# Comparison operands moved to PSUM, and spline messages summed by a second, u-weighted one-hot

## The chip, the cores and the metric

The kernel runs on one core of one Trainium2 chip. The metric is the device time of one execution in microseconds, the median of three runs. The profile is one more execution of the same program.

## What is computed

A graph of 6250 nodes with 64 features and 200000 edges (`src`, `dst`, sorted by `dst`) goes through four residual layers, each followed by a layer norm over the features.

```
x = LN(x + L0(x))   # attention over edges with 64 edge features, softmax over dst, sum, linear, relu
x = LN(x + L1(x))   # two dot-product attention convolutions, 4 heads, elu between
x = LN(x + L2(x))   # two spline convolutions, relu after each
x = LN(x + L3(x))   # h = (x @ W.T) * node_vec; sum of h over the edges of each node, plus its own row
# spline convolution, K = 2, u in [0, 1):
Z = einsum('ni,kio->nko', x, W)
msg = (1 - u) * Z[src, 0] + u * Z[src, 1]
out = segment_sum(msg, dst) / max(cnt, 1) + x @ lw + b      # cnt: edges of each dst
# the last layer sums the other way round: rows h[dst] are added at src
```

## The kernel before

**The work.** Edges are laid out in steps of 128, each of which touches one block of 128 destination nodes; 1611 such steps (rounded up to 1616) make 202 chunks of CH = 8 steps. A super-step is 128 steps, 16 chunks; there are 13, the last with 10 chunks. Five passes go over all edges: "ef" (the layer with edge features), "dot" twice, "spline" twice. A last loop over the 202 chunks is the layer L3.

**Gathers.** For each pass a projection writes a table of node rows to HBM (tab0 65 floats wide, tab64 64, tab128 128). In the pass GpSimd's queue issues, for every step, one indirect DMA that gathers 128 rows by the indices in idxb (lines 518 to 530, the DMA at line 524), eight to a chunk. Chunks land in slots in `ring`, and in attention passes also in `linN` and `hN`: 16 slots (SLOTS) for ef and dot, 4 for spline (USE, line 289). SP's queue loads the indices of a chunk (load_idx, line 408) once the slot that they will fill has been read: it waits for r_dve (VectorE has read it) and in dot passes for r_act (ScalarE has copied it). In the attention passes SP also loads, two chunks ahead, the destination numbers relative to the block, broadcast over the partitions (relrow, line 422).

**Attention passes** (attention, line 1131, on VectorE; super_step, line 760, on TensorE). A super-step has a first half, in which for each chunk VectorE builds a one-hot over the nodes (one_hot_nodes, line 1091), TensorE multiplies it with the nodes' own rows, and VectorE forms scores with the gathered rows (scores, line 1105); then the softmax with its running maxima; then a second half, in which for each chunk VectorE builds a one-hot over the edges (one_hot_edges, line 1097), multiplies the rows by the softmax weights (lines 1223 to 1227: one product in ef, four in dot) and TensorE adds the result into PSUM (add_chunk, line 735). Gathers of the next super-step go on during the softmax and the second half.

**Spline passes** (linear, line 1246). Per chunk: the one-hot over the edges, two products of the gathered rows with 1-u (invC) and u (uC), their sum into msg (lines 1254 to 1261), and TensorE's eight matmuls of one-hot and message (65 columns, the last a column of ones that counts the edges), the same add_chunk. Two records of the trace make one float32 matmul. one_hot and message have two buffers, freed by TensorE (b_free).

**Last layer** (keys, line 1327). Rows h[dst] are made by a one-hot over the nodes; rows of one step that go to the same source node are summed first by TensorE with a matrix of equal keys (line 1335, the keys of the edges as a row against keyC as a column); a product with a triangle (tri, line 1341) and a maximum find the edges whose key has occurred before, and these are sent to a spare row. GpSimd then issues for each step one indirect DMA that adds 128 rows to one of 16 tables in HBM (line 542). The index of a chunk is written (line 1350) once the scatters of two chunks before have landed.

**Names.** `iotaF` is a ramp 0 to 127 along the free axis, `iotaP` the partition's number, `relC` the edges' destination relative to the block in column form, `acc` PSUM's seven banks of sums, `sm` the eighth bank. `linN`, `hN`, `xN` are node arrays. `project` (lines 704 and 1053) multiplies the nodes by the weights; evac_spline (line 1070) copies the result out of PSUM, and SP writes it to the table (line 394).

**What orders the work.** Each engine's instructions stand in program order in its own queue; semaphores join them. VectorE's order in an attention pass is one_hot_nodes of the next chunk, then the scores of this one; in a spline pass one-hot, two products, sum.

## Time and profile before

| | |
|---|---|
| median of three runs | 15038.59 us |
| the three runs | 15032.0, 15038.59, 15050.99 us |
| span of the profiled execution | 15013.8 us |
| busy: TensorE / VectorE / ScalarE / GpSimd | 8143.6 / 5527.0 / 988.4 / 11103.7 us |
| granted TensorE clock, mean | 0.512 |
| mean DMA rate over the span | 58 GB/s |

The profiled execution is 24.8 us (0.17%) below the median; what lies around the span isn't in the trace. GpSimd (POOL) issues the indirect DMAs, and its busy time is the making of them, not the transfer. DVE is VectorE, PE TensorE's matmuls, PEld its weight loads, ACT ScalarE, SP the queue for plain DMAs. A duration of an instruction is from its start to its end; "idle before <- X" is the idle time of its engine ahead of it and what ended it.

### The profile page before, as it was taken

How to read it: one execution, taken by the hardware profiler on the slowest of the kernel's cores; microseconds unless marked ns; L12 is line 12 of the kernel's file. 1: busy time of each engine (PE TensorE's matmuls, PEld its weight loads, DVE VectorE, ACT ScalarE, POOL GpSimd, SP SyncE). 2: the span in 40 equal slices, each digit the busy share in tenths (PEclk: the TensorE clock that was granted, in tenths of full speed). 3: DMA queues.
4: the chain of work that ended last, by engine and by line, in shares of the span. 5: the costliest groups of instructions: out<-in, count | busy, mean ns of one | idle time of the engine just before them, and what ended most of it. 6: DMA issues, size and time to landing. Idle time of an engine off the chain costs nothing.

```text
span 15013.8 us, 155978 instructions
## 1 busy us (share of the span) xinstructions
PE 8143.6 (54%) x36062; PEld 7485.6 (50%) x36063; DVE 5527.0 (37%) x10201; ACT 988.4 (7%) x2824; POOL 11103.7 (74%) x9743
## 2 busy tenths in 40 slices
PE   3988886666666566666433333433333444444442
PEld 3777776566656556666433333333333444444442
DVE  2333333444445344444422222322222333333333
ACT  1111111000000000000000000000000000000000
POOL 4777773777776677777477777577777588888885
PEclk5555555555555555555555555555555555555555
DMA  4333331122221222222111111111111344444444
GB/s 135 70 70 74 77 77 37 43 50 50 49 48 35 50 47 46 46 46 48 41 50 50 50 50 50 47 50 50 50 50 50 57 68 70 68 69 69 68 70 109
DMA packets 950561, 874.97 MB, mean 58 GB/s; under 512 B 565876, under 2 KB 686786, under 8 KB 946364
## 3 DMA queue, kind: packets, MB, share of 16 engines
q0 software_dynamic: 492512, 427.63, 17.8%
q1 hardware_dynamic: 457947, 446.42, 10.3%
q14 instruction: 92, 0.75, 0.0%
q8 instruction: 10, 0.16, 0.0%
HBM read 778.23 MB, written 95.05 MB: 58 GB/s over the span
## 4 chain that ended last, share of the span: by engine, by line
POOL 68%; issue 21%; PE 4%; DMA 3%; DVE 2%; SPq 0%; POOLq 0%; ACT 0%; DVEq 0%; ACTq 0%
POOL ring L524 39%; POOL sums L542 14%; POOL linN L524 11%; POOL hN L524 3%; DMA sums<-ring,idxb 2%; PE acc L742 2%; PE acc L716 1%; PE acc L709 0%; DMA big<-sums 0%; PE acc L778 0%; PE acc L783 0%; DMA relrow<-rel_d 0%; POOL big L511 0%; DVE hN L1362 0%; PE acc L732 0%
## 5 line engine op out<-in xcount | busy, mean ns | idle before, releaser
L524 POOL DMA_INDIRECT ring<-tab,idxb x5728 | 6195.4, 1082 | 2434.0 <-issue 1744.1
L742 PE MATMUL acc<-msg,hot 128*128 128x65 f32 (+1 forms) x16160 | 3429.9, 408 | 2879.6 <-DVE msg L1261 2840.1
L742 PEld LDWEIGHTS acc<-msg,hot 128*128 128x128 f32 x16160 | 3337.5, 319 | 2995.6 <-issue 2995.4
L542 POOL DMA_INDIRECT sums<-ring,idxb x1616 | 2588.9, 1602 | 603.8 <-issue 439.6
L524 POOL DMA_INDIRECT linN<-tab,idxb x1776 | 1728.0, 973 | 541.3 <-issue 541.3
L783 PE MATMUL acc<-dstN,hot 128*128 x6464 | 1452.0, 423 | 857.0 <-DVE hot L1094 856.1
L783 PEld LDWEIGHTS acc<-dstN,hot 128*128 128x128 f32 x6464 | 1400.8, 331 | 924.3 <-issue 923.6
L849 PE MATMUL acc<-dstN,hot 128*128 x3232 | 741.5, 424 | 1639.9 <-DVE hot L1094 1639.9
L849 PEld LDWEIGHTS acc<-dstN,hot 128*128 128x128 f32 x3232 | 704.7, 331 | 1676.7 <-issue 1676.7
L1100 DVE TENSOR_TENSOR hot<-iotaF,relC 128x1024 f32<-128x1024 f32 x1010 | 1234.1, 1222 | 675.9 <-PE acc L742 651.6
L1254 DVE TENSOR_TENSOR msg<-ring,invC 128x512 f32<-128x512 f32 x404 | 279.7, 692 | 3039.3 <-DMA ring<-tab,idxb 3039.3
L778 PE MATMUL acc<-rhsE,efs 64*128 64x65 f32 x3232 | 1104.5, 442 | 185.8 <-DVE S L1115 70.1
L1094 DVE TENSOR_SCALAR hot<-relrow,iotaP 128x1024 f32<-128x1024 bf16 (+1 forms) x808 | 564.1, 702 | 1208.3 <-DMA relrow<-rel_d 1154.4
L778 PEld LDWEIGHTS acc<-rhsE,efs 64*128 64x128 f32 x3232 | 800.5, 306 | 221.0 <-issue 124.5
L1350 DVE CAST idxb<-Fm 128x8 int32<-128x8 f32 x202 | 38.2, 189 | 1950.8 <-DMA sums<-ring,idxb 1950.8
L860 PE MATMUL acc<-ring,big 128*128 128x64 f32 x3232 | 731.3, 421 | 0.0
L860 PEld LDWEIGHTS acc<-ring,big 128*128 128x128 f32 x3232 | 713.6, 333 | 0.0
L524 POOL DMA_INDIRECT hN<-tab,idxb x576 | 546.5, 949 | 175.5 <-issue 175.5
L1225 DVE TENSOR_TENSOR msg<-big,S 128x128 f32 (+1 forms) x1818 | 497.3, 328 | 0.0
L604 ACT COPY efs<-efs 64x128 f32 (+1 forms) x1616 | 341.3, 292 | 1601.1 <-DVEq L1117 1446.2
L1122 DVE SCALAR_TENSOR_TENSOR Fm<-acc,linN 128x512 f32<-128x512 f32 x148 | 102.1, 690 | 619.0 <-DMA linN<-tab,idxb 588.4
L779 PE MATMUL acc<-dstN,hot 128*128 x1616 | 303.4, 188 | 0.0
(234 smaller groups left out, 5046.4 us busy)
## 6 DMA issues: line engine op xcount, KB each, us to landing
relrow<-rel_d SPq DMA_DIRECT2D x808, 256.0 KB
ring<-keyR_d SPq DMA_DIRECT2D x202, 512.0 KB, 4.7
ring<-tab,idxb POOLq DMA_INDIRECT x5728, 2.5
efs<-eft_dram SPq DMA_DIRECT2D x202, 256.0 KB
linN<-tab,idxb POOLq DMA_INDIRECT x1776
sums<-ring,idxb POOLq DMA_INDIRECT x1616, 3.2
sums<-linN SPq DMA_DIRECT2D x16, 1568.0 KB, 17.5
big<-sums SPq DMA_DIRECT2D x16, 1568.0 KB, 7.0
```

Source lines behind the costliest of these rows:

```text
L524: pool.indirect_dma_start(slot(kind, j)[:, r, :], None, table, bass.IndirectOffsetOnAxis(ap=idxb[:, j, r:r + 1], axis=0)).then_inc(g_row[j ...
L542: pool.indirect_dma_start(sums_d[j * CH + r], bass.IndirectOffsetOnAxis(ap=idxb[:, j, r:r + 1], axis=0), sums_out[:, j, r * D:(r + 1) * D] ...
L604: ins = A.copy(ef[:, j % 2, r, :], efRF[:, j % 2, ds(at[r], P)])
L742: ins = T.matmul(accF[:, ds(at[r], cols)], hot[:, j % 2, r * P:(r + 1) * P], rhs(r), start=False, stop=False)
L778: T.matmul(d[:, 0:65], ef[:, j, st, :], rhsE[:, :], start=True, stop=True)
L779: ins = T.matmul(d[:, 65:68], hotB[:, j, st * P:(st + 1) * P], dstB[:, ds(o * 2, 3)], start=True, stop=True)
L783: ins = T.matmul(d, hot[:, j % 2, st * P:(st + 1) * P], dstN[:, ds(o, D)], start=True, stop=True)
L849: ins = T.matmul(acc[:, j, r * D:(r + 1) * D], hot[:, j, r * P:(r + 1) * P], dstN[:, ds(o, D)], start=True, stop=True)
L860: ins = T.matmul(acc[:, 2 + j, r * D:(r + 1) * D], same[:, j, r * P:(r + 1) * P], h_edge[:, j, r * D:(r + 1) * D], start=True, stop=True)
L1094: V.tensor_scalar(to[:, j % 2, :], relrow[:, j % 2, :], iotaP[:, 0:1], None, ALU.is_equal).then_inc(hot_rdy, 1)
L1100: V.tensor_tensor(hot[:, j % 2, :].rearrange("p (s n) -> p s n", n=P), iotaF[:, :].unsqueeze(1).to_broadcast([P, CH, P]), relC[:, ds(k0, C ...
L1225: ins = V.tensor_tensor(msg[:, j, :, q * w:(q + 1) * w], b[:, :, q * w:(q + 1) * w], ex[:, :, q:q + 1].to_broadcast([P, CH, w]), ALU.mult)
```

## The change

Three constants are copied once into the free part of PSUM's eighth bank: the ramp (iotaQ), the partition number (iotaC) and the triangle (triP). The one-hots over nodes and edges and the triangle product read them from there, and the one-hot over nodes becomes a TENSOR_TENSOR with iotaC broadcast where it was a TENSOR_SCALAR. In the last layer the keys in column form are copied into PSUM (keyP) and read from there. The spline table's row gets 129 floats: Z0, a one, and Z1 - Z0 (the weights are subtracted once at the start). VectorE no longer touches the gathered rows of the spline passes; it makes a second one-hot whose ones are u (hotU, in the space of efs), eight instructions for a chunk, and TensorE multiplies the first one-hot with Z0 and the one, and the second with Z1 - Z0, into the same sums. The gather slots of the spline passes are given back by TensorE (b_free). The matmuls of the attention passes are as before.

```diff
@@ -43,6 +43,8 @@
...
 TABLES = 2 * CH
+SW = 2 * D + 1
+USE_L = 4
 assert LAST % 2 == 0 and GROUPS * GB == BLOCKS and GB * AC <= BANK
@@ -126,6 +128,7 @@
...
         efR = efs[D:P, :, :, :]
+        hotU = efs[:, :, :, :].rearrange("p a s e -> p a (s e)")
         idxb = sb("idxb", [P, SLOTS, CH], i32)
@@ -203,9 +205,18 @@
...
-        acc = ctx.enter_context(nc.psum_tensor("acc", [P, GROUPS, BANK], f32))
-        accF = acc[:, :, :].rearrange("p a b -> p (a b)")
-        sm = ctx.enter_context(nc.psum_tensor("sm", [P, BANK], f32))
+        ps = ctx.enter_context(nc.psum_tensor("ps", [P, GROUPS + 1, BANK], f32))
+        psF = ps[:, :, :].rearrange("p a b -> p (a b)")
+        acc = ps[:, 0:GROUPS, :]
+        accF = psF[:, 0:GROUPS * BANK]
+        sm = ps[:, GROUPS, :]
+
+        iotaQ = sm[:, P:2 * P]
+        triP = sm[:, 2 * P:3 * P]
+        iotaC = sm[:, 3 * P:3 * P + 1]
+
+        keyP = psF[:, 4 * BANK:4 * BANK + STEPS]
+        assert STEPS - 3 * BANK <= P
@@ -285,8 +296,8 @@
...
         TABS = [tab0, tab64[0], tab64[1], tab128[0], tab128[1]]
-        WIDTH = {"ef": 65, "dot": D, "spline": 2 * D}
-        USE = {"ef": SLOTS, "dot": SLOTS, "spline": 4}
+        WIDTH = {"ef": 65, "dot": D, "spline": SW}
+        USE = {"ef": SLOTS, "dot": SLOTS, "spline": USE_L}
         hotB = hot[:, :, 0:CH * P // 2].bitcast(bf16)
@@ -382,7 +393,7 @@
...
             rel = [Tally() for _ in range(2)]
-            free = {"r_dve": Tally(SLOTS), "r_act": Tally(SLOTS)}
+            free = {"r_dve": Tally(SLOTS), "r_act": Tally(SLOTS), "b_free": Tally(2 + 3 * CHUNKS)}
             dots = Tally()
@@ -399,7 +410,7 @@
...
                 relse = {"ef": [("r_dve", r_dve)], "dot": [("r_dve", r_dve), ("r_act", r_act)],
-                         "spline": [("r_dve", r_dve)]}[kind]
+                         "spline": [("b_free", b_free)]}[kind]
                 use = USE[kind]
@@ -732,16 +743,28 @@
...
-            def add_chunk(k0, j, rhs, cols, needs_msg):
+            def add_chunk(k0, j, cols):
...
                 pe.wait_ge(hot_rdy, t_hot.next())
-                if needs_msg:
-                    pe.wait_ge(msg_rdy, t_msg.next())
+                pe.wait_ge(msg_rdy, t_msg.next())
                 for r in range(CH):
-                    ins = T.matmul(accF[:, ds(at[r], cols)], hot[:, j % 2, r * P:(r + 1) * P], rhs(r),
+                    ins = T.matmul(accF[:, ds(at[r], cols)], hot[:, j, r * P:(r + 1) * P], msg[:, j, r, 0:cols],
                                    start=False, stop=False)
-                return ins
+                ins.then_inc(b_free, 1)
+
+            def add_rows(k0, j):
+
+                at = offsets(k0)
+                z = slot("spline", j)
+                pe.wait_ge(hot_rdy, t_hot.next())
+                pe.wait_ge(g_row[j], rows[j].next(CH * 16))
+                for r in range(CH):
+                    e = slice(r * P, (r + 1) * P)
+                    T.matmul(accF[:, ds(at[r], D + 1)], hot[:, j % 2, e], z[:, r, 0:D + 1], start=False, stop=False)
+                    ins = T.matmul(accF[:, ds(at[r], D)], hotU[:, j % 2, e], z[:, r, D + 1:SW],
+                                   start=False, stop=False)
+                ins.then_inc(b_free, 1)
@@ -828,12 +850,16 @@
...
                     super_step(SUPERS - 1, LAST)
+                    for j in range(SLOTS):
+                        rows[j].next((SUPERS - (j >= LAST)) * CH * 16)
                 else:
+                    use = USE[kind]
                     open_acc()
-                    with loop(pe, CHUNKS // 2, [(t_hot, 2), (t_msg, 2)]) as i:
-                        for j in range(2):
-                            add_chunk((i * 2 + j) * CH, j, lambda r: msg[:, j, r, 0:65], 65,
-                                      True).then_inc(b_free, 1)
+                    with loop(pe, CHUNKS // use, [(t_hot, use)] + [(rows[j], CH * 16) for j in range(use)]) as i:
+                        for j in range(use):
+                            add_rows(i * (use * CH) + j * CH, j)
+                    for j in range(CHUNKS % use):
+                        add_rows((CHUNKS // use * use + j) * CH, j)
                     close_acc()
@@ -1005,7 +1031,12 @@
...
                 v.sem_inc(s, k)
+            v.wait_ge(i_trc, 4 * ngr + 1)
+            V.tensor_copy(iotaQ, iotaF[:, :])
+            V.tensor_scalar(triP, iotaF[:, :], iotaP[:, 0:1], None, ALU.is_lt)
+            link(V.tensor_copy(iotaC, iotaP[:, :]))
             v.wait_ge(i_w, 16 * W_LOADS)
+            link(V.tensor_tensor(rhs2[:, :, D:2 * D], rhs2[:, :, D:2 * D], rhs2[:, :, 0:D], ALU.subtract))
@@ -1070,14 +1101,17 @@
...
                     lin = linN[:, ds(g * (GB * D) + lo * D, n * D)]
-                    st = big[:, ds(g * (GB * 2 * D) + lo * 2 * D, n * 2 * D)]
+                    st = big[:, ds(g * (GB * SW) + lo * SW, n * SW)]
                     if n == 6:
                         o4 = o.rearrange("p a (b w) -> p a b w", w=3 * D)
+                        s4 = st.rearrange("p (a b w) -> p a b w", b=2, w=SW)
                         V.tensor_copy(lin.rearrange("p (a b w) -> p a b w", b=2, w=D), o4[:, :, :, 2 * D:])
-                        V.tensor_copy(st.rearrange("p (a b w) -> p a b w", b=2, w=2 * D), o4[:, :, :, 0:2 * D])
+                        V.tensor_copy(s4[:, :, :, 0:D], o4[:, :, :, 0:D])
+                        V.tensor_copy(s4[:, :, :, D + 1:SW], o4[:, :, :, D:2 * D])
                     else:
                         V.tensor_copy(lin, o[:, 0, 2 * D:])
-                        ins = V.tensor_copy(st, o[:, 0, 0:2 * D])
+                        V.tensor_copy(st[:, 0:D], o[:, 0, 0:D])
+                        ins = V.tensor_copy(st[:, D + 1:SW], o[:, 0, D:2 * D])
                 return ins
@@ -1091,14 +1125,14 @@
...
                 v.wait_ge(l_rel[j % 2], relT[j % 2].next(16))
-                V.tensor_scalar(to[:, j % 2, :], relrow[:, j % 2, :], iotaP[:, 0:1], None,
+                V.tensor_tensor(to[:, j % 2, :], relrow[:, j % 2, :], iotaC.to_broadcast([P, CH * P]),
                                 ALU.is_equal).then_inc(hot_rdy, 1)
...
                 V.tensor_tensor(hot[:, j % 2, :].rearrange("p (s n) -> p s n", n=P),
-                                iotaF[:, :].unsqueeze(1).to_broadcast([P, CH, P]),
+                                iotaQ.unsqueeze(1).to_broadcast([P, CH, P]),
                                 relC[:, ds(k0, CH)].unsqueeze(2).to_broadcast([P, CH, P]),
@@ -1243,25 +1277,20 @@
...
-            def linear(kind, li):
+            def linear(kind):
                 use = USE[kind]
...
                 def chunk(k, j):
-                    one_hot_edges(k, j)
-                    v.wait_ge(g_row[j], rows[j].next(CH * 16))
-                    z = slot(kind, j)
-                    m = msg[:, j % 2, :, 0:D]
-                    V.tensor_tensor(m, z[:, :, 0:D], invC[:, ds(k, CH)].unsqueeze(2).to_broadcast([P, CH, D]),
-                                    ALU.mult)
-                    pv = (prod, prod2)[j % 2].rearrange("p (s w) -> p s w", w=D)
-                    V.tensor_tensor(pv, z[:, :, D:2 * D],
-                                    uC[:, ds(k, CH)].unsqueeze(2).to_broadcast([P, CH, D]),
-                                    ALU.mult).then_inc(r_dve, 1)
-                    v.wait_ge(r_dve, t_r.next())
-                    V.tensor_tensor(m, m, pv, ALU.add).then_inc(msg_rdy, 1)
-
-                with loop(v, CHUNKS // use, [(t_b, use), (t_r, use)] +
-                          [(rows[j], CH * 16) for j in range(use)]) as i:
+                    v.wait_ge(b_free, t_b.next())
+                    V.tensor_tensor(hot[:, j % 2, :].rearrange("p (s n) -> p s n", n=P),
+                                    iotaQ.unsqueeze(1).to_broadcast([P, CH, P]),
+                                    relC[:, ds(k, CH)].unsqueeze(2).to_broadcast([P, CH, P]), ALU.is_equal)
+                    for r in range(CH):
+                        ins = V.tensor_scalar(hotU[:, j % 2, r * P:(r + 1) * P], iotaQ, relC[:, ds(k + r, 1)],
+                                              uC[:, ds(k + r, 1)], ALU.is_equal, ALU.mult)
+                    ins.then_inc(hot_rdy, 1)
+
+                with loop(v, CHUNKS // use, [(t_b, use)]) as i:
                     for j in range(use):
@@ -1294,15 +1323,14 @@
...
-            link(V.tensor_scalar(invC[:, :], uC[:, :], -1.0, 1.0, ALU.mult, ALU.add))
-            link(V.memset(msg[:, :, :, D:D + 1], 1.0))
             v.wait_ge(z_tab, 16 * 2 * TABLES)
+            link(V.memset(big[:, 0:BLOCKS * SW].rearrange("p (b w) -> p b w", w=SW)[:, :, D:D + 1], 1.0))
             for li in (3, 4):
...
                 link(V.tensor_tensor(l3, l3, biasS[:, li - 3:li - 2, :].to_broadcast([P, BLOCKS, D]), ALU.add))
-                linear("spline", li)
+                linear("spline")
                 if li == 3:
@@ -1318,15 +1346,15 @@
...
             v.sem_inc(t_rdy, 2)
-            V.tensor_scalar(tri, iotaF[:, :], iotaP[:, 0:1], None, ALU.is_lt)
             link(V.tensor_scalar(spare, iotaP[:, 0:1], float(SB), float(BLOCKS), ALU.mult, ALU.add))
             v.wait_ge(k_col, 16)
+            link(V.tensor_copy(keyP, keyC))
             t_h, t_t, t_same = Tally(4 * CHUNKS - 2), Tally(), Tally()
...
                 for j in range(2):
-                    key = keyC[:, ds(i * (2 * CH) + j * CH, CH)]
+                    key = keyP[:, ds(i * (2 * CH) + j * CH, CH)]
                     v.wait_ge(d_rdy, t_h.next())
@@ -1340,7 +1368,7 @@
...
                                          same[:, j, :].rearrange("p (s e) -> p s e", e=P),
-                                         tri.unsqueeze(1).to_broadcast([P, CH, P]), ALU.mult))
+                                         triP.unsqueeze(1).to_broadcast([P, CH, P]), ALU.mult))
                     link(V.tensor_reduce(seen, waste.rearrange("p (s e) -> p s e", e=P), X, ALU.max))
```

## Rows read from the trace of the kernel before

**Rows 1.** The chain that ended last, by line.
```profile
POOL ring L524 39%; POOL sums L542 14%; POOL linN L524 11%; POOL hN L524 3%; DMA sums<-ring,idxb 2%; PE acc L742 2%; PE acc L716 1%; PE acc L709 0%; DMA big<-sums 0%; PE acc L778 0%; PE acc L783 0%; DMA relrow<-rel_d 0%; POOL big L511 0%; DVE hN L1362 0%; PE acc L732 0%
```
**Rows 2.** Windows: us; busy PE, PEld, DVE, ACT, POOL (instructions); PEclk; DMA share; GB/s.
```profile
196.00:2440.00 2244.00, 1933.78 (x8335) 1645.18 (x8336) 806.89 (x1977) 353.41 (x1668) 1687.08 (x1616) 0.52 0.34 72
2440.00:4870.00 2430.00, 1576.78 (x7155) 1463.62 (x7154) 1104.80 (x2398) 187.14 (x343) 1735.14 (x1616) 0.52 0.20 45
...
7250.00:9520.00 2270.00, 822.63 (x3490) 769.41 (x3490) 665.89 (x859) 15.74 (x34) 1656.08 (x1616) 0.50 0.20 49
...
11790.00:14890.00 3100.00, 1430.29 (x6463) 1393.53 (x6462) 1024.32 (x1615) 236.34 (x404) 2588.93 (x1616) 0.50 0.46 68
```
**Rows 3.** POOL's waits in the first dot pass: total us, times, longest.
```profile
POOL ring L524 <- DMA idxb<-idx_d: 192.7, 1, 192.7
```
**Rows 4.** Timeline of the first spline pass: start, us, engine, instruction, idle before.
```profile
7607.84 1.22 DVE L1100 TENSOR_TENSOR hot<-iotaF,relC 128x1024 f32<-128x1024 f32 x1
...
7608.31 1.55 POOL L524 DMA_INDIRECT ring<-tab,idxb  x1 [0.30 <-issue]
```
**Rows 5.** Timeline, second half of a super-step of the first dot pass.
```profile
4728.85 1.23 DVE L1100 TENSOR_TENSOR hot<-iotaF,relC 128x1024 f32<-128x1024 f32 x1 [1.31 <-PE acc L742]
4729.01 1.89 POOL L524 DMA_INDIRECT ring<-tab,idxb  x1 [0.30 <-issue]
4729.99 0.18 DVE L1223 COPY msg<-S 128x32 f32 x1
4730.09 0.89 DVE L1225 TENSOR_TENSOR msg<-big,S 128x128 f32 x4
...
4732.24 1.23 DVE L1100 TENSOR_TENSOR hot<-iotaF,relC 128x1024 f32<-128x1024 f32 x1 [1.27 <-PE acc L742]
```
**Rows 6.** Timeline, first half of a super-step of the first dot pass.
```profile
4601.94 1.30 POOL L524 DMA_INDIRECT linN<-tab,idxb  x1 [0.30 <-issue]
4602.38 0.75 DVE L1094 TENSOR_SCALAR hot<-relrow,iotaP 128x1024 f32<-128x1024 bf16 x1 [1.60 <-DMA relrow<-rel_d]
...
4603.04 0.68 DVE L1122 SCALAR_TENSOR_TENSOR Fm<-acc,ring 128x512 f32<-128x512 f32 x1
4603.55 0.94 POOL L524 DMA_INDIRECT linN<-tab,idxb  x1 [0.30 <-issue]
```
**Rows 7.** Timeline of the last layer.
```profile
12521.86 0.26 DVE L1350 CAST idxb<-Fm 128x8 int32<-128x8 f32 x1 [8.96 <-DMA sums<-ring,idxb]
...
12524.08 1.23 DVE L1341 TENSOR_TENSOR big<-big,Fm 128x1024 f32<-128x1024 f32 x1 [0.15 <-DVE big L1335]
...
12524.51 2.21 POOL L542 DMA_INDIRECT sums<-ring,idxb  x1 [0.31 <-issue]
```
**Rows 8.** Groups by line and form: busy us, mean ns; idle before.
```profile
L1094 DVE TENSOR_SCALAR hot<-relrow,iotaP 128x1024 bf16<-128x1024 bf16 x202 | 103.4, 517 | 703.0 <-DMA relrow<-rel_d 695.7 <-DVE accS L1237 7.3
...
L1206 DVE TENSOR_SCALAR msg<-iotaF,small 4x128 f32<-4x128 f32 x26 | 8.0, 308 | 0.9
```
**Rows 9.** Timeline, end of the first spline pass.
```profile
9454.89 0.94 POOL L524 DMA_INDIRECT ring<-tab,idxb  x1 [0.30 <-issue]
9460.14 0.69 DVE L1254 TENSOR_TENSOR msg<-ring,invC 128x512 f32<-128x512 f32 x1 [10.11 <-DMA ring<-tab,idxb]
...
9462.30 3.67 PE L742 MATMUL acc<-msg,hot 128*128 128x65 f32 x16 [9.59 <-DVE msg L1261]
```
**Rows 10.** Windows: first and second half of a dot super-step, first half in ef.
```profile
3168.50:3269.80 101.30, 57.53 (x257) 55.53 (x257) 34.12 (x49) 10.21 (x17) 77.22 (x80) 0.50 0.30 68
...
3286.40:3347.00 60.60, 55.66 (x269) 51.75 (x267) 38.11 (x102) 0.00 (x0) 49.39 (x37) 0.58 0.11 20
610.30:710.90 100.60, 94.01 (x384) 76.85 (x384) 23.74 (x83) 23.68 (x112) 76.50 (x80) 0.50 0.47 106
```
**Rows 11.** DVE's waits: ef from 610.3 to 2340.5, dot from 2816.6 to 4762.6.
```profile
DVE big L1113 <- DMA hN<-tab,idxb: 104.6, 20, 9.1
...
DVE Fm L1122 <- DMA linN<-tab,idxb: 248.0, 37, 8.1
```

10 lines of the change are left out of this document (4 added, 6 removed).

## The prediction

> **What bounds the kernel now.** I read the chain that ended last first: the gathers (line 524) and scatters (line 542) that GpSimd (POOL) issues hold 67% of it, three tiles of gathers and one of scatters [rows 1]. Then the busy time by stage, cut at the five passes over the edges and the last layer: every stage has exactly 1616 POOL instructions, eight for each of 202 chunks [rows 2]. Then the timeline inside the stages. Left alone, a gather takes 0.94 us and the next starts 0.30 later, so 1.24 us each; a scatter takes 1.54, so 1.84. In a pass POOL waits for an index load once, before its first gather [rows 3], so a pass lasts 1616 such steps plus whatever lengthens a single one. Against 1616 x 0.94 = 1519 us, the stages of rows 2 show an excess of 168 (edge-feature pass), 216 (each dot pass), 137 (each spline pass), and against 1616 x 1.54 = 2489, 100 in the last layer: 975 us together, with the two stages that are not shown.
>
> What makes a step long? In the spline pass VectorE (DVE) builds its one-hot from 7607.84 to 7609.06; the gather that starts inside it takes 1.55 and ends 0.80 after it [rows 4]. A gather reads its indices some 0.14 after its start and needs 0.80 more, so the reader is to see a read held until the one-hot ends. In a dot pass's second half the same one-hot stretches a gather to 1.89: 4730.08 + 0.80 = 4730.90 within a few hundredths [rows 5]. In the first half a TENSOR_SCALAR of 0.75, both sides in SBUF, holds back the end of a gather that began before it (4603.13 + 0.11 = 4603.24), while the SCALAR_TENSOR_TENSOR behind it, with one input in PSUM, runs across the next gather's read at 4603.69 and costs nothing: 0.94 [rows 6]. In the last layer a product of two SBUF tiles makes a scatter 2.21 [rows 7]. So DVE instructions with two SBUF inputs, or in the fast one-input form, hold POOL; those with one input in PSUM don't.
>
> **The change, part by part.**
>
> Spline passes. The edge one-hot reads the PSUM copy of the ramp, and the three message instructions with two SBUF inputs go. By rows 6 neither the one-hot nor the eight new u-weighted ones (first input in PSUM, per-partition scalars in SBUF) should hold POOL. Of 137 I leave 5: 2 x 132 = 264 gained. Work added: DVE gets eight TENSOR_SCALARs of 128 columns. No row has that form; between the COPY at 0.18 [rows 5] and the 0.31 of a 128-column TENSOR_SCALAR on few partitions [rows 8] it is 1.4 to 2.5 us a chunk, I take 2, so DVE has 1.22 + 2 where it had 1.22 + 3 x 0.69, in a chunk of 8 x 1.24 = 9.9. Cover: POOL's chunk; gone only past 9.9 us. TensorE gets 32 instead of 16 matmul records: 16 take 3.67 [rows 9], so 7.3 a chunk, under 9.9 too. Its queue now itself waits for the rows' landing; behind that wait stand only later chunks. The gather slot is released by TensorE's end of the chunk instead of DVE's read, 7.3 after landing instead of about 1.4. SP's index load waits for it, and POOL for that load; with four slots there are 40 us from a gather to the reuse, and landing (5) plus 7.3 plus an index load leave over 20 (from the last gather's start to DVE's read it is 5.25 [rows 9]). At the pass's end the tail is exposed: DVE's 2.1 plus 3.67 become 7.3, 1.6 more, twice. Evacuations of the projection are split and the table rows written by SP are 516 instead of 512 bytes: at most 1 us a pass beyond what the matmuls of the next group hide. Together 259.
>
> Dot passes. First half: the node one-hot goes from the 0.75 form to one with a PSUM operand at 1.22 (the TENSOR_TENSOR of the same size, [rows 5]) and stops holding POOL. Second half of a super-step: POOL shows 49.4 busy for 37 gathers, 14.6 too many over 16 chunks, or 0.91 a chunk; the first half 77.2 for 80, 2.0 too many [rows 10]. The 0.91 is a lock-step: a chunk lasts 3.4 (the next one-hot starts 3.39 later, paced by TensorE [rows 5]), two gathers are 2.49, and the third read always meets the 1.22 one-hot just after its start. After the change only the four message products hold it, 0.89 long. To stay in step the wait would have to be 3.43 - 2.49 = 0.94, longer than that. So it drifts, and a read meets the products in 0.89/1.24 of the cases and then waits half of them: 0.32 a chunk. Over the 192 chunks that have gathers beside them 61 remain, plus 10 of small instructions: 216 - 71 = 145, twice 290. Bounds: 0.07 a chunk, if POOL gets in at each boundary between products (a quarter of the length), to 0.94 if the COPY ahead of them (0.10 more) closes the gap. I take 0.32, as POOL's hold in rows 5 ends with a long instruction and no row shows one ending between short ones. The slower one-hot: 16 x 0.47 = 7.5 a super-step at most; in eleven super-steps DVE waits 248 us for gathered rows of one tile alone [rows 11], 22 each, so it is covered.
>
> Edge-feature pass. Here the cover is thin. DVE waits for gathered rows only 104.6 in ten super-steps of 173.0 [rows 11], so TensorE and DVE alone need 162.5. The bf16 one-hot goes from 0.52 [rows 8] to 1.22: 16 x 0.70 = 11 if all of it were exposed, zero if none. TensorE is busy 94.0 of the first half's 100.6, DVE 23.7 [rows 10], so most hides under TensorE; I take 3. Then 165.5, against POOL's 16 x 9.95 + 16 x 0.19 = 162: TensorE becomes the bound. 173.0 - 165.5 = 7.5, over twelve super-steps 90 (bounds 0 and 125).
>
> Last layer. The comparison with the keys, the triangle product and the node one-hot each keep one SBUF input. DVE then waits 8.96 for landings [rows 7], so 0.47 more is hidden. 100 less 10: 90. POOL stays the bound, at 1.84 a scatter.
>
> Start. Three copies into PSUM, the subtraction of the weights, one copy of the keys: 3 us more.
>
> Sum: 259 + 290 + 90 + 90 - 3 = 726. The profiled execution spans 15013.8; the median of the three timed runs is 15038.6, 0.17% above it, and I take the sum off the median: 14312.
>
> One rule speaks against the size of it. The Trainium skill, "SBUF — State Buffer", section "Who interferes with whom", says that VectorE's two-port modes lock GpSimd out, and infers that `tensor_tensor` does not stall descriptor generation, because that needs the shared write interface. Rows 4, 5 and 7 speak against this inference: there a TENSOR_TENSOR does stretch a gather or scatter, through its read.
>
> **The rivals.**
>
> 1. *The dot passes stay in step* with the message products: 0.94 a chunk. 726 - 2 x 192 x 0.62 = 488, so 14550. For it: the limit is only 0.05 away, and the COPY in front of the products might count. Against: in rows 5 POOL gets its read in while that COPY runs. Chance 0.13.
>
> 2. *Only the fast one-input form mattered*, the rest being another delay at the same time. Then just the first halves gain (2.0 and 1.3 a super-step, some 12 each) and part of the last layer, about 90: 14950. The rule of the skill named above gives this. Against: rows 4, where no such form is near. Chance 0.02.
>
> 3. *A PSUM operand frees nothing.* Then the node one-hots hold POOL for 1.22 instead of 0.75, on average (1.22² - 0.75²)/(2 x 1.24) = 0.37 more in 808 chunks: 300 slower, 15340. Rows 6 show the contrary. Chance 0.02.
>
> 4. *The wider row costs POOL*, on the other side: line 524 of the two spline passes, 3232 gathers of 516 bytes. If such a row needed two descriptors where 512 bytes need one, the nearest dearer row is the scatter's 1.54, 0.60 more: 3232 x 0.60 = 1939, so 16250. It decides from 726/3232 = 0.22 us a gather on. Against: the narrower rows of the dot passes and the spline's 512 bytes both cost 0.94. For it: none of them is over 512 bytes. Chance 0.05.
>
> **How the numbers follow.** The forecast has 0.78. Its own spread is dot waits between 0.07 and 0.5 a chunk (100 less, 70 more), the edge-feature pass between 0 and 125 (90 more, 35 less) and residues of 25: 14160 to 14450. With rival 1 the range goes up to 14570; outside are the rest and the corners. Three runs spread by 0.13%, so 0.2% (30 us) is about what can be told from no change. Slower is rivals 3 and 4, 0.07. Faster is the forecast with rivals 1 and 2, 0.93, less 0.01 for sums that fall together near zero: 0.92.
>
> **What would show it.** Gathers at 0.94 throughout both spline passes, POOL busy near 1524 in each, and no index wait within them. In the dot passes POOL near 1590 with single steps of at most 1.9 beside the message products; at 1700, rival 1. In the edge-feature pass super-steps near 165 with POOL sometimes waiting for an index load. Scatter steps of 1.54 alone. Spline gathers over 1.1 us would be rival 4. The prediction is wrong if the excess stays while DVE's operands come from PSUM, or if POOL starts to wait for slots in the spline passes.

## The result and the profile after

The changed kernel takes 14309.67 us (median of four runs, 14300.53 to 14316.57) against 15044.16 us before (four runs, 15032.0 to 15050.99): a ratio of 0.9511, 95% interval 0.9497 to 0.9524. The forecast was 14312. Its profiled execution spans 14308.7 us against 15013.8: 705 us less. The medians differ by 734 because the profile of before lay 30 us under its own median and this one lies 1 us under. The prediction's sum, 726 us, is to be held against 705.

That agreement is partly luck, as the stages show. A stage runs here from POOL's first gather in a pass to its first in the next (the last layer: to the end), read from the timeline.

| stage | before: POOL busy, then gap, stage | after: POOL busy, then gap, stage | saved | predicted |
|---|---|---|---|---|
| edge features | 1687.1, 192.7, 2372.0 | 1550.6, 293.6, 2366.6 | 5.4 | 90 |
| dot, first | 1735.1, 128.9, 2356.2 | 1536.5, 149.6, 2178.6 | 177.6 | 145 |
| dot, second | 1734.6, 154.1, 2380.9 | 1536.8, 173.0, 2202.3 | 178.6 | 145 |
| spline, first | 1656.1, 88.1, 2236.3 | 1528.5, 91.3, 2112.3 | 124.0 | 130 |
| spline, second | 1657.0, 111.1, 2260.3 | 1528.5, 113.0, 2133.9 | 126.4 | 130 |
| last layer | 2588.9, 128.0, 3209.6 | 2494.4, 127.5, 3114.8 | 94.8 | 90 |
| start | | | -1.8 | -3 |

"Gap" is the time from POOL's last gather of the stage to the next stage's first. One term is 85 us too large, two are 66 us too small together. Identical code gives POOL's busy time of a pass within some 5 us from one profile to the next (1524.6 to 1528.5 for the spline passes), so smaller differences mean nothing. The edge-feature stage varies more: 2346.5 to 2368.6 in this profile and the six below that leave its code as it is here, so what it saved lies somewhere between 3 and 25 us.

The windows of three of these stages in the profile after (edge features, first dot, first spline), columns as in [rows 2]:

```profile
196.00:2300.00 2104.00, 1836.98 (x7818) 1561.17 (x7819) 887.62 (x1851) 339.06 (x1600) 1550.57 (x1616) 0.52 0.37 75
2567.00:4597.00 2030.00, 1442.08 (x6544) 1349.88 (x6544) 1094.54 (x2231) 156.56 (x284) 1536.40 (x1616) 0.52 0.25 52
...
6947.90:8969.00 2021.10, 1423.95 (x6432) 1387.17 (x6432) 758.75 (x1811) 0.00 (x0) 1528.38 (x1616) 0.50 0.25 53
```

Every pass still has 1616 gathers. A pass's floor at 0.943 us each (the mean of undisturbed gathers) is 1524; the spline passes are 4 us over it, the dot passes 12.

The chain that ended last, by line, answers to [rows 1]:

```profile
POOL ring L535 31%; POOL sums L553 9%; POOL linN L535 8%; PE ps L752 6%; PE ps L801 4%; DMA sums<-ring,idxb 3%; POOL hN L535 2%; PE ps L875 2%; PE ps L886 2%; DMA relrow<-rel_d 2%; PE ps L727 1%; DVE hot L1128 1%; PE ps L802 1%; PE ps L720 0%; DMA big<-sums 0%
```

POOL's gathers and scatters held 67% of it; now 50%. L752 is add_chunk and L801 the edge-feature product, both on TensorE: it has entered the chain in the attention passes.

**Spline pass.** The timeline of the first one:

```profile
7000.11 0.64 PE L764 MATMUL ps<-ring,hot 128*128 128x65 f32 x2
7000.28 0.95 POOL L535 DMA_INDIRECT ring<-tab,idxb  x1 [0.30 <-issue]
...
7000.96 0.64 PE L764 MATMUL ps<-ring,hot 128*128 128x65 f32 x2
...
7006.44 1.23 DVE L1285 TENSOR_TENSOR hot<-ps,relC 128x1024 f32<-128x1024 f32 x1 [6.06 <-PE ps L765]
7006.53 0.94 POOL L535 DMA_INDIRECT ring<-tab,idxb  x1 [0.30 <-issue]
7007.58 2.63 DVE L1289 TENSOR_SCALAR efs<-ps,relC,uC 128x128 f32<-128x128 f32 x8
```

Where [rows 4] had a gather of 1.55, the one that starts inside the one-hot here (7006.53) takes 0.94, and no gather of the pass takes over 0.96, with rows of 516 bytes. A step of two float32 products comes each 0.85 us (7000.11 to 7000.96); a chunk takes 7.1 from its first record's start to its last one's end, as the 7.3 allowed.

**Dot pass, second half of a super-step**, to be read beside [rows 5]:

```profile
3250.27 0.89 DVE L1259 TENSOR_TENSOR msg<-big,S 128x128 f32 x4
3250.99 0.99 POOL L535 DMA_INDIRECT ring<-tab,idxb  x1 [0.30 <-issue]
...
3255.86 1.23 DVE L1134 TENSOR_TENSOR hot<-ps,relC 128x1024 f32<-128x1024 f32 x1 [1.27 <-PE ps L752]
3256.04 0.94 POOL L535 DMA_INDIRECT ring<-tab,idxb  x1 [0.30 <-issue]
...
3257.09 0.92 DVE L1259 TENSOR_TENSOR msg<-big,S 128x128 f32 x4
3257.28 0.95 POOL L535 DMA_INDIRECT ring<-tab,idxb  x1 [0.30 <-issue]
```

The one-hot at 3255.86 reads PSUM (ps), and the gather that starts 0.18 after it, nearly the phase of the 1.89 in [rows 5] (0.16), takes 0.94. The gather of 3257.28 has its read, some 0.14 after its start, in the middle of the four products, which have two SBUF inputs each, and still takes 0.95.

**Edge-feature pass.** POOL's waits for index loads from 196 to 2300 (total, times, longest):

```profile
POOL ring L535 <- DMA idxb<-idx_d: 159.2, 6, 127.8
```

The window of one first half, columns as in [rows 10]:

```profile
609.50:708.10 98.60, 94.45 (x384) 76.82 (x384) 35.02 (x83) 23.69 (x112) 74.57 (x79) 0.50 0.49 107
```

127.8 of the 159.2 is the wait ahead of POOL's first gather; the rest is new, 30 us of it in three waits after 1800 us, when the 16 slots were full. The window, which takes in what VectorE does before and behind TensorE's part, got 2.0 shorter, 100.6 to 98.6, and TensorE is busy 94.45 of it. TensorE's own part, from its first matmul to its last, is 95.2 in both kernels (611.1 to 706.3): it is full, and it did not get shorter.

### The profile page after: what moved, and what is told of

It is laid out like the page before. It is cut to its first block, busy times and chain, and to the rows that moved or that the text cites. A ratio compares the mean times of both kernels' runs of the same rounds, so it can differ in the third digit from the quotient of the medians.

```text
span 14308.7 us, 172621 instructions
## 1 busy us (share of the span) xinstructions
PE 9552.0 (67%) x42526; PEld 8897.3 (62%) x42527; DVE 6212.9 (43%) x12252; ACT 985.2 (7%) x2824; POOL 10220.2 (71%) x9743
## 4 chain that ended last, share of the span: by engine, by line
POOL 51%; PE 19%; issue 18%; DMA 6%; DVE 4%; ACT 1%; SPq 1%; POOLq 0%; DVEq 0%; ACTq 0%
POOL ring L535 31%; POOL sums L553 9%; POOL linN L535 8%; PE ps L752 6%; PE ps L801 4%; DMA sums<-ring,idxb 3%; POOL hN L535 2%; PE ps L875 2%; PE ps L886 2%; DMA relrow<-rel_d 2%; PE ps L727 1%; DVE hot L1128 1%; PE ps L802 1%; PE ps L720 0%; DMA big<-sums 0%
## 5 line engine op out<-in xcount | busy, mean ns | idle before, releaser
L553 POOL DMA_INDIRECT sums<-ring,idxb x1616 | 2494.4, 1544 | 605.8 <-issue 410.2
L764 PE MATMUL ps<-ring,hot 128*128 128x65 f32 x6464 | 2072.1, 423 | 1211.6 <-DMA ring<-tab,idxb 1211.6
L764 PEld LDWEIGHTS ps<-ring,hot 128*128 128x128 f32 x6464 | 1747.5, 330 | 1287.0 <-issue 1287.0
L765 PE MATMUL ps<-ring,efs 128*128 128x64 f32 x6464 | 2037.0, 419 | 0.0
L752 PEld LDWEIGHTS ps<-msg,hot 128*128 128x128 f32 x9696 | 1961.1, 316 | 70.8 <-issue 70.5
L752 PE MATMUL ps<-msg,hot 128*128 128x68 f32 (+1 forms) x9696 | 1976.5, 403 | 34.8 <-DVE msg L1259 25.3
L806 PE MATMUL ps<-dstN,hot 128*128 x6464 | 1451.2, 423 | 589.8 <-DVE hot L1128 588.5
L806 PEld LDWEIGHTS ps<-dstN,hot 128*128 128x128 f32 x6464 | 1401.7, 331 | 654.0 <-issue 651.8
L875 PE MATMUL ps<-dstN,hot 128*128 x3232 | 741.4, 424 | 1547.0 <-DVE hot L1128 1547.0
L765 PEld LDWEIGHTS ps<-ring,efs 128*128 128x128 f32 x6464 | 1766.1, 333 | 0.0
L875 PEld LDWEIGHTS ps<-dstN,hot 128*128 128x128 f32 x3232 | 704.5, 330 | 1583.8 <-issue 1583.8
L1285 DVE TENSOR_TENSOR hot<-ps,relC 128x1024 f32<-128x1024 f32 x404 | 494.7, 1225 | 2511.1 <-PE ps L765 2510.4
L801 PE MATMUL ps<-rhsE,efs 64*128 64x65 f32 x3232 | 1104.3, 442 | 193.8 <-DVE hot L1128 124.3
L1134 DVE TENSOR_TENSOR hot<-ps,relC 128x1024 f32<-128x1024 f32 x606 | 741.7, 1224 | 696.8 <-PE ps L752 673.1
L801 PEld LDWEIGHTS ps<-rhsE,efs 64*128 64x128 f32 x3232 | 800.2, 306 | 233.4 <-issue 133.9
```

The lines of the kernel that those rows point to most:

```text
L553: pool.indirect_dma_start(sums_d[j * CH + r], bass.IndirectOffsetOnAxis(ap=idxb[:, j, r:r + 1], axis=0), sums_out[:, j, r * D:(r + 1) * D] ...
L752: ins = T.matmul(accF[:, ds(at[r], cols)], hot[:, j, r * P:(r + 1) * P], msg[:, j, r, 0:cols], start=False, stop=False)
L764: T.matmul(accF[:, ds(at[r], D + 1)], hot[:, j % 2, e], z[:, r, 0:D + 1], start=False, stop=False)
L765: ins = T.matmul(accF[:, ds(at[r], D)], hotU[:, j % 2, e], z[:, r, D + 1:SW], start=False, stop=False)
L801: T.matmul(d[:, 0:65], ef[:, j, st, :], rhsE[:, :], start=True, stop=True)
L806: ins = T.matmul(d, hot[:, j % 2, st * P:(st + 1) * P], dstN[:, ds(o, D)], start=True, stop=True)
```

## The experiments

Each ran three rounds (ef_grouped five) beside the kernel before on the same chip; ratios are to that kernel. They stand in the order of the questions. Unless told otherwise an edit is made to the changed kernel.

### Is the edge-feature pass bound by TensorE?

**ef_less_pe** leaves out the three-column bf16 matmul and with it the destination's share of the score in the edge-feature layer (the reduction reads three other columns).

```diff
-  T.matmul(d[:, 0:65], ef[:, j, st, :], rhsE[:, :], start=True, stop=True)
-  ins = T.matmul(d[:, 65:68], hotB[:, j, st * P:(st + 1) * P],
-                 dstB[:, ds(o * 2, 3)], start=True, stop=True)
+  ins = T.matmul(d[:, 0:65], ef[:, j, st, :], rhsE[:, :], start=True, stop=True)
```

> The changed kernel, with the three-column bf16 matmul of every edge step in the edge-feature pass left out (the destination's share of the attention score is left out of the result). It takes 0.19 us x 8 from TensorE's 5.88 us a chunk. Theory 1 (TensorE sets the pace): first halves fall by about 20 us until GpSimd's 160 us a super-step is the bound, the stage from 2367 to about 2250, total about 14195. Theory 2 (the loop of loads of relrow and VectorE's one-hot sets the pace): stage within 20 us of 2367.

Measured: 14185.23 us, ratio 0.9443 (0.9427 to 0.9459). The stage falls from 2366.6 to 2261.2, no wait for slots is left, the gap shrinks from 293.6 to 220.2. TensorE set the pace: with less of its work and all of VectorE's, 105 us come back.

**ef_fast_onehot** gives that pass its short one-hot (TENSOR_SCALAR from SBUF) back.

```diff
-  V.tensor_tensor(to[:, j % 2, :], relrow[:, j % 2, :], iotaC.to_broadcast([P, CH * P]),
-                  ALU.is_equal).then_inc(hot_rdy, 1)
+  if to is hot:
+      V.tensor_tensor(to[:, j % 2, :], relrow[:, j % 2, :], iotaC.to_broadcast([P, CH * P]),
+                      ALU.is_equal).then_inc(hot_rdy, 1)
+  else:
+      V.tensor_scalar(to[:, j % 2, :], relrow[:, j % 2, :], iotaP[:, 0:1], None,
+                      ALU.is_equal).then_inc(hot_rdy, 1)
```

> The changed kernel, but in the edge-feature pass the node one-hot is built as before (TENSOR_SCALAR from SBUF, 0.52 us instead of 1.22). Theory 1: TensorE's own matmuls of the first half set the pace of that pass (94 us of some 100), so the stage stays near 2367 us and the total within 20 us below 14310. Theory 2: the slower one-hot is exposed (0.7 us x 16 in each super-step), so the stage falls by 90 to 130 us and the total to about 14200.

Measured: 14254.11 us, ratio 0.9487 (0.9471 to 0.9503); stage 2331.5, POOL busy 1554.1. 35 us less in 13 super-steps, 2.7 each: more than the first theory gave and less than the second, and the longer one-hot is exposed by that much. TensorE's own stretches agree: over ten super-steps its first half is 1.8 us shorter and starts 1.0 sooner after the second half before it. The prediction had allowed 3, so the 85 us that are missing in this stage are not the one-hot's.

**ef_fast_grouped** keeps this and lets TensorE do the four float32 matmuls of a group of four steps first, then the four bf16 ones, where each step had one of either.

```diff
+  for r in range(grp):
+      T.matmul(acc[:, g, r * AC:r * AC + 65], ef[:, j, g * grp + r, :], rhsE[:, :], start=True, stop=True)
...
-  T.matmul(d[:, 0:65], ef[:, j, st, :], rhsE[:, :], start=True, stop=True)
```

> The changed kernel with the node one-hot of the edge-feature pass in its fast form from SBUF, and TensorE's matmuls of that pass's first half ordered by kind: four float32 ones, then the four bf16 ones, where they alternated. The alternating pair takes 0.735 us in the trace. Theory 1 (TensorE's time is all that counts there): the stage follows TensorE; if grouping saves 0.1 us a step, 12 us a super-step until GpSimd's 160 is reached, total down by up to 100 against the fast one-hot alone; if the order costs TensorE nothing, no change. Theory 2 (another engine sets the pace): no change even if TensorE's steps get shorter.

Measured: 14176.22 us (14174.87 to 14180.47), ratio 0.9429 (0.9413 to 0.9444), the fastest of all; stage 2238.6, no waits, gap 190.5. TensorE's timeline in the changed kernel:

```profile
650.33 0.68 PE L801 MATMUL ps<-rhsE,efs 64*128 64x65 f32 x2
650.94 0.19 PE L802 MATMUL ps<-dstN,hot 128*128 x1
651.06 0.68 PE L801 MATMUL ps<-rhsE,efs 64*128 64x65 f32 x2
```

The timeline of ef_fast_grouped:

```profile
1000.46 1.97 PE L798 MATMUL ps<-rhsE,efs 64*128 64x65 f32 x8 [2.08 <-DVE S L1156]
1002.36 0.27 PE L805 MATMUL ps<-dstN,hot 128*128 x4
1002.56 1.97 PE L798 MATMUL ps<-rhsE,efs 64*128 64x65 f32 x8
```

Alternating, a step takes 0.73 us (650.33 to 651.06); grouped, four take 2.10 (1000.46 to 1002.56), 0.53 each. The same matmuls, 29% less time. Over 16 chunks of eight steps, from these rows: 94 us against 67.

**ef_grouped** is the grouping alone; the one-hot keeps its PSUM operand.

> The changed kernel with TensorE's matmuls in the ef pass grouped (four fp32 ones of a group of edge columns, then its four bf16 ones); the one-hot keeps its operand in PSUM. Theory 1 (TensorE set the pace of the changed ef pass; the slower one-hot costs POOL nothing and is hidden once TensorE is short of the pace): ef pass busy on POOL about 1547 us where the same grouping with the fast SBUF one-hot has 1555.7, no waits for slots, stage 2229 to 2245 us where the changed kernel has 2366.6, total 14165 to 14185, ratio 0.941 to 0.944. Rival (the longer one-hot stands in VectorE's own chain and is exposed in every super-step, 2.7 us or more each of 13): the stage is 35 us or more longer than with the fast one-hot, 2275 us or more, total 14215 or more.

Measured: 14205.56 us, ratio 0.9455 (0.9442 to 0.9467); stage 2276.4, POOL busy 1546.8, no waits, gap 237.5. The theory that I had put first fell: with TensorE short, the longer one-hot costs 38 us (2276.4 - 2238.6), 2.9 a super-step, as much as without the grouping. TensorE's waits in ten super-steps of the changed kernel (total, times, longest):

```profile
PE ps L801 <- DVE hot L1128: 59.1, 10, 5.9
...
PE ps L801 <- DVE S L1149: 12.1, 30, 1.2
```

The same of ef_grouped:

```profile
PE ps L798 <- DVE S L1152: 205.6, 139, 2.6
PE ps L798 <- DVE hot L1131: 60.8, 11, 5.9
```

In the changed kernel TensorE hardly waits between chunks (12.1 us in all). Grouped, it waits 139 times in 160 chunks, 1.5 us each, for VectorE's reduction into S, which frees its bank; with the short one-hot (ef_fast_grouped) the same wait comes 140 times at 1.0 us. VectorE gets to the reduction only behind its one-hot. I read this as the two engines standing in one ring with the one-hot in it; the order of VectorE's instructions wasn't varied.

**before_grouped** is the grouping in the kernel before.

> The kernel before with the same grouping of the ef pass's matmuls and nothing else. Theory 1 (in the kernel before POOL's descriptor work sets the pace of the ef pass, 172.8 us a super-step, and TensorE stands just under it): the stage of 2372 us gets shorter by no more than 0 to 60 us, mostly in what follows POOL's last gather (gap after it, 192.7 us before); POOL busy stays near 1687; total 14970 to 15035, ratio 0.996 to 1.000. Rival (TensorE set the pace already in the kernel before): the stage gets shorter by 100 us or more, total under 14940, ratio under 0.994.

Measured: 15016.1 us against 15030.47, ratio 0.9991 (0.9982 to 1.0); stage 2372.8 where it was 2372.0. With POOL's steps stretched, TensorE's 27 us a super-step are worth nothing. Two limits stood side by side, and only taking both away gains.

### Which instructions held POOL in the dot passes?

**edges_sbuf** lets the edge one-hot of the attention passes read the ramp from SBUF again.

```diff
-  iotaQ.unsqueeze(1).to_broadcast([P, CH, P]),
+  iotaF[:, :].unsqueeze(1).to_broadcast([P, CH, P]),
```

> The changed kernel, but the edge one-hot of the attention passes reads its ramp from SBUF again. Theory 1 (its two SBUF inputs put the gathers in step with the chunk, 0.9 us each): GpSimd's busy time in each dot pass rises from 1537 to about 1710 and each dot stage by 150 to 175 us; in the edge-feature pass the busy time rises too but the stage by under 15 us, as TensorE bounds it; total 14600 to 14670. Theory 2 (the message products were the holders): under 50 us in all.

Measured: 14604.39 us, ratio 0.9721 (0.9705 to 0.9738). POOL busy in the dot passes 1696.2 and 1699.9 instead of 1536.5 and 1536.8, stages 142 and 150 us longer, a little less than expected; in the edge-feature pass 1688.2, all of the excess of before, and its stage is still only 7 us longer (2373.5), as was expected of a stage that TensorE bounds. The second half of a dot super-step:

```profile
3295.05 1.23 DVE L1134 TENSOR_TENSOR hot<-iotaF,relC 128x1024 f32<-128x1024 f32 x1 [1.31 <-PE ps L752]
3295.20 1.88 POOL L535 DMA_INDIRECT ring<-tab,idxb  x1 [0.30 <-issue]
3296.19 0.18 DVE L1257 COPY msg<-S 128x32 f32 x1
3296.28 0.89 DVE L1259 TENSOR_TENSOR msg<-big,S 128x128 f32 x4
3297.39 0.94 POOL L535 DMA_INDIRECT ring<-tab,idxb  x1 [0.30 <-issue]
3298.44 1.23 DVE L1134 TENSOR_TENSOR hot<-iotaF,relC 128x1024 f32<-128x1024 f32 x1 [1.26 <-PE ps L752]
3298.64 1.84 POOL L535 DMA_INDIRECT ring<-tab,idxb  x1 [0.30 <-issue]
```

The lock-step of [rows 5] is back from one operand: 3295.05 + 1.23 + 0.80 = 3297.08 = 3295.20 + 1.88. The next gather but one, at 3298.64, meets the next one-hot (3298.44) in the same phase.

**one_product** joins the four message products of the dot passes into one of 128x512.

```diff
-  for q in hd:
-      ins = V.tensor_tensor(msg[:, j, :, q * w:(q + 1) * w], b[:, :, q * w:(q + 1) * w],
-                            ex[:, :, q:q + 1].to_broadcast([P, CH, w]), ALU.mult)
+  ins = V.tensor_tensor(msg[:, j, :, 0:D].rearrange("p s (h w) -> p s h w", w=w),
+                        b[:, :, 0:D].rearrange("p s (h w) -> p s h w", w=w),
+                        ex.unsqueeze(3).to_broadcast([P, CH, heads, w]), ALU.mult)
```

> The changed kernel, but the message of a dot chunk is made by one TENSOR_TENSOR over all four heads (128x512) instead of four of 128x128. Theory 1: a gather's read gets in at the boundary between short products, so one long product holds it where four didn't: GpSimd's busy time in each dot pass rises from 1537 by 15 to 40 us (0.69 us long: 0.19 us a chunk if reads come at random), total 14330 to 14380. Theory 2: the reads simply fall beside the products, whatever their length: busy within 5 us, total as the changed kernel.

Measured: 14316.25 us, ratio 0.9523 (0.9507 to 0.9539); POOL busy 1547.0 and 1546.8, 10 more a pass. The right direction, and less than expected. Two gathers beside the joined product:

```profile
3251.16 0.69 DVE L1258 TENSOR_TENSOR msg<-big,S 128x512 f32 x1
3251.48 1.18 POOL L535 DMA_INDIRECT ring<-tab,idxb  x1 [0.30 <-issue]
...
3257.96 0.94 POOL L535 DMA_INDIRECT ring<-tab,idxb  x1 [0.30 <-issue]
3257.98 0.70 DVE L1258 TENSOR_TENSOR msg<-big,S 128x512 f32 x1
```

The first is held to the product's end (3251.85 + 0.81 = 3252.66 = 3251.48 + 1.18), 0.24 long, where the four short ones cost the gathers 0.05 and 0.01 in the rows above. Over the whole pass 135 gathers have their read (taken 0.14 after the start) inside the joined product and are 17.8 us longer together; in the changed kernel 133 have it inside the four short ones, and are 4.0 us longer together. The second gather starts 0.02 ahead of the product, its read would come 0.12 after the product's start, and it isn't held.

### Did the spline passes gain from the operand or from the new way to sum?

**psum_only** is the kernel before with the constants and keys in PSUM (and so with the node one-hot as a TENSOR_TENSOR), and the spline messages still made by VectorE with two products and a sum.

```diff
-  iotaF[:, :].unsqueeze(1).to_broadcast([P, CH, P]),
+  iotaQ.unsqueeze(1).to_broadcast([P, CH, P]),
...
-  key = keyC[:, ds(i * (2 * CH) + j * CH, CH)]
+  key = keyP[:, ds(i * (2 * CH) + j * CH, CH)]
```

> The kernel before with the PSUM constants and PSUM keys alone; the spline passes keep their 512-byte rows and the three message instructions on VectorE with two SBUF inputs each. Theory 1: in the spline passes only the one-hot held the gathers, so the rewritten messages add next to nothing: GpSimd busy under 1545 in each spline pass, total 14290 to 14335. Theory 2: the three message instructions, 2.06 us in a row, hold a gather in turn once the one-hot doesn't: 0.3 to 0.6 us a chunk, busy 1590 to 1650, total 14430 to 14550.

Measured: 14293.07 us, ratio 0.9513 (0.9497 to 0.9529), the same as the whole change within the interval. (Its edge-feature stage is 2346.5, the shortest of those with this code; no run explains it.) Spline passes: POOL busy 1535.9 and 1535.7 against 1528.5, stages 2115.5 and 2139.2 against 2112.3 and 2133.9. The second one-hot and TensorE's doubled work are worth 8 us in two passes, less than a measurement can tell. Why the old messages cost so little, the timeline of psum_only's first spline pass says:

```profile
7996.23 0.94 POOL L533 DMA_INDIRECT ring<-tab,idxb  x1 [0.30 <-issue]
7996.35 0.69 DVE L1267 TENSOR_TENSOR msg<-ring,invC 128x512 f32<-128x512 f32 x1 [6.89 <-DMA ring<-tab,idxb]
7996.96 0.68 DVE L1270 TENSOR_TENSOR Fm<-ring,uC 128x512 f32<-128x512 f32 x1
7997.48 0.98 POOL L533 DMA_INDIRECT ring<-tab,idxb  x1 [0.30 <-issue]
```

The products start when a landing wakes VectorE, here 0.12 after a gather's start, and the next gather's read comes as one product ends: 0.98. Ten us later, in the next chunk, the phase is the same (products from 8006.40, gathers at 8006.26 and 8007.50, the latter 1.01). It is so in 200 of 201 chunks of the pass: the first product starts 0.05 to 0.3 us after a gather.

**spline_sbuf** lets both one-hots of the changed spline passes read the ramp from SBUF.

```diff
-  iotaQ.unsqueeze(1).to_broadcast([P, CH, P]),
+  iotaF[:, :].unsqueeze(1).to_broadcast([P, CH, P]),
...
-  ins = V.tensor_scalar(hotU[:, j % 2, r * P:(r + 1) * P], iotaQ, relC[:, ds(k + r, 1)],
+  ins = V.tensor_scalar(hotU[:, j % 2, r * P:(r + 1) * P], iotaF[:, :], relC[:, ds(k + r, 1)],
```

> The changed kernel, but the two one-hots of the spline passes read their ramp from SBUF: the TENSOR_TENSOR has two SBUF inputs again, and the eight u-weighted TENSOR_SCALARs have a single SBUF input and SBUF output. Theory 1: both hold GpSimd: at least 0.6 us a chunk for the long one, as in the kernel before, and more for the eight behind it: busy 1650 to 1800 in each spline pass instead of 1529, total 14550 to 14850. Theory 2: the message instructions of the kernel before were what mattered there: busy under 1560, total under 14380.

Measured: 14482.56 us, ratio 0.9634 (0.9618 to 0.965). Both passes have the same code and cost differently. POOL's group by line in the first pass, with its busy time and the mean of one:

```profile
L535 POOL DMA_INDIRECT ring<-tab,idxb x1616 | 1602.6, 992 | 664.9 <-issue 492.4 <-DMA idxb<-idx_d 172.5
```

And in the second pass:

```profile
L535 POOL DMA_INDIRECT ring<-tab,idxb x1616 | 1642.3, 1016 | 582.7 <-issue 492.4 <-DMA idxb<-idx_d 90.3
```

74 and 114 us more than 1528.5: the direction that was expected, and less of it. In the first pass only 73 of 202 chunks had the long one-hot hold a gather, 72 us together (in the second 112 chunks, 111 us); the eight short TENSOR_SCALARs held 2 to 3 us in all, in SBUF as they were.

### What made the last layer's scatters long?

**tri_sbuf** puts the triangle back into SBUF, in the changed kernel.

```diff
-  triP.unsqueeze(1).to_broadcast([P, CH, P]), ALU.mult))
+  Fm[:, 0, :].unsqueeze(1).to_broadcast([P, CH, P]), ALU.mult))
```

> The changed kernel, but the triangle of the last layer is in SBUF again, so its product (1.2 us) has two SBUF inputs. Theory 1: that product made up most of the 100 us of excess in the last layer: busy there rises from 2494 by 50 to 80 us, total 14360 to 14390. Theory 2: it was the node one-hot in its fast form: busy within 10 us.

Measured: 14293.43 us, ratio 0.9507 (0.9491 to 0.9523). Nothing came back (busy 2493.3, was 2494.4), against the theory: the product with two SBUF inputs alone doesn't hold a scatter here. The timeline says why:

```profile
12003.55 1.54 POOL L553 DMA_INDIRECT sums<-ring,idxb  x1 [0.30 <-issue]
12003.90 1.23 DVE L1370 TENSOR_TENSOR big<-big,Fm 128x1024 f32<-128x1024 f32 x1 [0.15 <-DVE big L1364]
...
12005.40 1.54 POOL L553 DMA_INDIRECT sums<-ring,idxb  x1 [0.30 <-issue]
```

The reads, some 0.14 after the starts, are at 12003.69 and 12005.54; the product runs from 12003.90 to 12005.13, between them. In [rows 7] the scatter started 0.43 after the product. Two more kernels were made to see what had put it there.

**last_fast** gives the last layer's node one-hot its short form from SBUF; keys and triangle stay in PSUM. **last_fast_tri** does that and puts the triangle into SBUF.

```diff
-  one_hot_nodes(j, hot)
+  v.wait_ge(l_rel[j], relT[j].next(16))
+  V.tensor_scalar(hot[:, j, :], relrow[:, j, :], iotaP[:, 0:1], None, ALU.is_equal).then_inc(hot_rdy, 1)
```

> The changed kernel with the last layer's node one-hot in its short form from SBUF again; triangle and keys stay in PSUM. Theory 1 (holds come from the one-hot's start alone, since the product reads PSUM): POOL busy in the last layer 2505 to 2525 us where the changed kernel has 2494.4, total 14310 to 14345, ratio 0.952 to 0.955. Rival (the one-hot's length only shifts the phase, nothing is held): busy 2490 to 2500, total within 10 us of 14310.

> The changed kernel with the last layer's node one-hot in its short form from SBUF and the triangle in SBUF, so that the last layer's two VectorE operands are as in the kernel before but for the keys. Theory 1 (the triangle's product is hit by a read of POOL's only where the one-hot and the first scatter set its phase so): POOL busy in the last layer 2560 to 2595 us, total 14375 to 14410, ratio 0.956 to 0.959. Rival (the product is never hit in the order of the changed kernel, the keys' operand carried the cost): busy under 2530, total under 14345, ratio under 0.954.

Measured: last_fast 14307.63 us, ratio 0.952 (0.9506 to 0.9535), POOL busy 2522.2; last_fast_tri 14373.67 us, ratio 0.9562 (0.9548 to 0.9577), POOL busy 2587.0. The first one's time can't be told from the changed kernel's; its 28 us more of POOL's work stand in the trace. Changed alone, the triangle costs nothing (2493.3) and the one-hot 28; together they cost 93, nearly the 94.5 of the kernel before, so that 2 us at most are left for the keys, whose operand was never changed alone. The timeline of last_fast_tri:

```profile
12529.80 0.75 DVE L1361 TENSOR_SCALAR hot<-relrow,iotaP 128x1024 f32<-128x1024 bf16 x1
12530.11 1.86 POOL L553 DMA_INDIRECT sums<-ring,idxb  x1 [0.30 <-DVE idxb L1381]
...
12531.84 1.23 DVE L1372 TENSOR_TENSOR big<-big,Fm 128x1024 f32<-128x1024 f32 x1 [0.15 <-DVE big L1366]
...
12532.27 2.21 POOL L553 DMA_INDIRECT sums<-ring,idxb  x1 [0.30 <-issue]
```

The short one-hot holds the first scatter 0.32 (to 12530.55 + 1.42 = 12531.97), the product comes 0.47 earlier because the one-hot is shorter, and so the second scatter's read, at 12532.41, falls inside the product and is held to its end: 12533.07 + 1.41 = 12534.48 = 12532.27 + 2.21. In [rows 7] the same: 12524.08 + 1.23 + 1.41 = 12526.72 = 12524.51 + 2.21.

## Why the prediction was right, and where it was wrong

**The mechanism held.** A VectorE instruction with two SBUF inputs, or in the fast one-input form, holds a gather's or scatter's index read to its end, if the gather starts after it does (the border is given in the last section); with one input in PSUM it doesn't. The read is taken to come 0.14 after the gather's start, as in the prediction. In the first spline pass of the kernel before 201 gathers have their read inside the long one-hot, and all of them are longer, 122 us together. In the same pass of psum_only it is 201 again, the ramp in PSUM, and they are 0.2 us longer together. edges_sbuf, spline_sbuf and psum_only show it from three sides, and rivals 2 and 3 are refuted by them: psum_only changes nothing but where operands lie, with the node one-hot's form that follows from it, and gives the whole gain, and edges_sbuf, where no fast one-input form is touched, takes 291 us of it away (spans 14599.4 and 14308.7). The Trainium skill, "SBUF — State Buffer", section "Who interferes with whom", has the same rule: an instruction with at most one SBUF input outside the two-port modes doesn't contend with GpSimd, one with two contends with GpSimd's reads. With this rule the traces agree (0.94 beside the PSUM form at 3256.04, 1.88 beside the other), while the inference in the same section that descriptor generation isn't stalled by `tensor_tensor` is contradicted by the gather of 1.88. The row that the prediction rested the PSUM half of the rule on was thin: the SCALAR_TENSOR_TENSOR of [rows 6] ends at 4603.72, 0.03 after the read, so a hold would have made that gather 0.97 instead of 0.94. It took the runs to show it.

**Edge-feature pass: the step that failed.** I wrote that DVE waits 104.6 for gathered rows in ten super-steps, "so TensorE and DVE alone need 162.5". That subtracts one engine's wait from a period that another engine was filling. The longest of these waits in the super-step from 611 us, in the kernel before:

```profile
706.11 0.19 PE L779 MATMUL acc<-dstN,hot 128*128 x1
...
708.67 0.43 DVE L1113 TENSOR_TENSOR big<-acc,hN 128x260 f32<-128x260 f32 x1 [7.96 <-DMA hN<-tab,idxb]
...
710.98 0.47 PE L790 MATMUL acc<-ident,S 128*128 128x128 f32 x1 [4.68 <-DVE S L1168]
```

VectorE waits from 700.71 to 708.67, but until 706.30 TensorE works; only the last 2.4 us stood in nobody's work. TensorE's waits in ten super-steps of the kernel before:

```profile
PE acc L778 <- DVE hot L1094: 52.0, 10, 5.2
PE acc L790 <- DVE S L1168: 51.5, 10, 5.8
...
PE acc L778 <- DVE S L1115: 16.0, 13, 2.1
```

The second is the wait behind the first half, for the last scores, and the only one in which late gathers could cost much. In the changed kernel it is

```profile
PE ps L813 <- DVE S L1202: 19.3, 10, 1.9
```

so a super-step gained 3.2 us there, not 10. TensorE's matmuls of the first half took 95.7 before and 95.9 after (means of the same ten super-steps). Of the 3.2 another 0.8 went to a longer stretch between the second half and the next first one, where TensorE waits for the one-hot, and 1.3 to the second half (52.0 to 53.3). The second half's time goes with the granted clock: 54.9 us where it was 0.50, the 1.2 GHz level, throughout, 50.2 where its mean was 0.60; the first came twice in the ten super-steps before and five times in those after. TensorE's granted clock had been 0.50 through the first half and the softmax before it, in both kernels; what makes it rise in one second half and not in another wasn't tried. So a super-step of 173.05 became one of 172.29 (165.5 in the prediction). POOL gained 136 us, near the 132 of the prediction (173.0 to 162 in twelve super-steps), ran ahead until it waited for slots, and the gap after its last gather grew by 101: the gain turned into waiting, some 5 us were left of 90. ef_less_pe and ef_fast_grouped show the cause: with less work on TensorE the same stage falls by over 100. The term for the longer one-hot, 3 us a super-step, measured 2.7 and 2.9.

**Dot passes: a term mis-sized, and one left out.** POOL's excess was to fall from 216 to 71 a pass; it fell to 17 (1536.5 against the prediction's 1519; against 1524 it is 12), 8 more than in a spline pass. The 0.32 a chunk for the message products was 0.02: 4.0 us over 192 chunks. I had chosen between 0.07 and 0.94 by a hold that ends with a long instruction; the lower end was the near one, since a read gets in between two products of some 0.3 us. one_product moves this by 10 us a pass. What was left out is the end of the pass: the gap after POOL's last gather grew by 21 and 19 us, because TensorE's and VectorE's work there didn't get shorter: from the start of the last super-step TensorE takes 95.5 us in the first dot pass (93.3 before), and it starts 15.4 ahead of the end of POOL's last gather where it had started 33.9 ahead. 198 - 20 = 178 each. Rival 1, the lock-step, is refuted.

**Spline passes.** 250 against 259, from the reason given. The tails grew by 3 and 2 us instead of 1.6 each. VectorE's eight TENSOR_SCALARs take 2.63 us (2 was taken, within bounds of 1.4 to 2.5), which the chunk of 9.9 covers; with the ramp in SBUF they take 2.31 (spline_sbuf). TensorE's chunk takes 7.1 (7.3), POOL waits for no slot. That the messages were taken off VectorE was hardly any part of the gain: psum_only has 7 us more of POOL's work in each pass.

**Last layer.** 94.8 against 90. The size was right, the picture too simple: I had three operands that each hold, and it is a chain in which the first hold and the length of the one-hot set the product's phase.

**Rival 4** is refuted: gathers of 516-byte rows take 0.94 to 0.96.

The total came within 2 us of the median by luck, through errors that cancel: 85 us too much in the edge-feature pass, 66 too little in the dot passes, 9 too much in the spline passes and 5 too little in the last layer leave the sum 21 too large, and the median that it was taken from stood 25 above the profiled execution.

## What to carry to other kernels

Where GpSimd issues indirect DMAs back to back, count VectorE's instructions with two SBUF inputs beside them, move a constant operand to PSUM, and expect the gain in the stages where GpSimd is really last; this alone gave all that the larger rewrite gave. Before a wait is credited as slack, look for how much of it another engine was working: only what is left over can be gained. Once GpSimd is off the bound, try TensorE's matmuls grouped by type, and keep the short one-hot where TensorE waits for VectorE; the two together made the fastest kernel here.

## What the runs showed that I hadn't expected

- A float32 matmul of 65 columns and a bf16 one of 3, alternating, take 0.73 us a pair; four and four take 2.10, 0.53 a pair, both at a granted clock of 0.50, the 1.2 GHz level. What makes the change of type dear wasn't tried.
- A hold depends on the length of the single instruction: 133 reads inside four products of 0.28 each (0.89 together) cost 4.0 us in a pass, 135 inside one of 0.69 cost 17.8; eight TENSOR_SCALARs from SBUF in 2.3 us cost 2 to 3 us in a whole pass. The largest hold that is left in the changed kernel is of the long kind: the edge-feature pass has one message product of 0.69, and 118 reads inside it cost 19 us.
- The border is sharp. In the first spline pass of spline_sbuf all 128 gathers that started between 0.2 us before and 0.04 after the two-input one-hot took 0.94 to 0.96, and all 72 that started 0.05 to 0.22 after it took 1.8 to 2.0; in the second pass one gather of 201 falls out of this. Whether a hold happens is thus a matter of phase: the same code cost 74 us in one pass and 114 in the next.
